# Values projected in the first stage, x and context loaded token-first in quarters, and constant products on TensorE around the first attention and at the end of top-k

## The edit

- x and the context lie token-first in memory; x comes in four transfers of four sequences, each with its own semaphore, and the statistics of a quarter start with it. Weights that are used late have a second semaphore, `later_loads`, which is waited for at the end of a1.
- The values of layer 1 are projected in the first block, 16 products in four banks and four ScalarE copies; the copy of the context, the product and the VectorE copy leave a1.
- `busy_array` multiplies two constants into a bank that nobody reads: 17 times at the end of a1, up to 32 times in the first six steps of the first attention, 14 and 16 times at the end of top-k.
- ScalarE's tables are loaded at the ends of blocks by `preload_act_table`.

```diff
+        def busy_array(out, n):
+            for _ in range(n):
+                nc.tensor.matmul(out[:, :], ones16, const16[:, 0:512], start=True, stop=True)
...
 # first block
-                sp.dma_start(x_all[:, :, :], d["x"].rearrange("b t d -> t b d")).then_inc(x_loaded, 16)
+                for q in range(4):
+                    sp.dma_start(x_all[:, 4 * q:4 * q + 4, :], d["x"][:, 4 * q:4 * q + 4, :]).then_inc(x_arrived[q], 16)
...
-                act.dma_start(context[:, :, :], d["context"].rearrange("b k d -> k b d")).then_inc(ctx_loaded, 16)
+                act.dma_start(context[:, :, :], d["context"]).then_inc(ctx_loaded, 16)
...
+                nc.scalar.preload_act_table(ACT.Sqrt)
...
                 batched_rstd(0, None, act, 2 * NB)
+                act.wait_ge(memory_set, 4)
+                for g in range(4):
+                    act.wait_ge(values1_projected, g + 1)
+                    nc.scalar.copy(values1[:, 4 * g:4 * g + 4, :, 0:DH1].rearrange("p b h e -> p (b h) e"),
+                                   bank[3 + g][0:CK, :].rearrange("p (n e) -> p n e", e=DH1)
+                                   ).then_inc(values1_copied, 1)
...
+                for g in range(4):
+                    for j in range(4):
+                        last = nc.tensor.matmul(bank[3 + g][0:CK, j * 128:(j + 1) * 128], context_t[:, 4 * g + j, :],
+                                                wkv1[:, 128:256], start=True, stop=True)
+                    last.then_inc(values1_projected, 1)
...
-                dve.wait_ge(x_loaded, 16)
-                for b in range(NB):
-                    nc.vector.bn_stats(bn[:, b, :], x_all[:, b, :]).then_inc(bn_done, 1)
+                for q in range(4):
+                    dve.wait_ge(x_arrived[q], 16)
+                    for b in range(4 * q, 4 * q + 4):
+                        nc.vector.bn_stats(bn[:, b, :], x_all[:, b, :]).then_inc(bn_done, 1)
+                    if q:
+                        dve.wait_ge(bn_done, 4 * q)
+                        for b in range(4 * q - 4, 4 * q):
+                            nc.vector.bn_aggr(moments[:, b, :], bn[:, b, :])
...
 # a1
-                        nc.gpsimd.tensor_copy(rawT[(u + 1) % 2], context_t[:, b, :]).then_inc(a1_rawT_ready, 1)
...
-                        nc.vector.tensor_copy(values1[:, b, :, 0:DH1], bank[6 + u][0:CK, 336:464].rearrange(
-                            "p (h e) -> p h e", h=H1)).then_inc(a1_values1_ready, 1)
...
-                        nc.tensor.matmul(bank[6 + u][0:CK, 336:464], rawT[u], wkv1[:, 128:256], start=True, stop=True
...
                 skewed(pe, NB, 4, step, unroll=2)
+                pe.wait_ge(later_loads, 16 * N_LATER[0])
+                busy_array(bank[0], 17)
...
 # a2, TensorE
+                FILL_SCORES, FILL_WEIGHTS = (5, 0, 3, 6, 6, 5), (0, 0, 0, 3, 4)
+                def fill(counts, i):
+                    if isinstance(i, int) and i < len(counts):
+                        busy_array(bank[7], counts[i])
                 def step(i, u):
                     other = (u + 1) % 2
+                    fill(FILL_SCORES, i)
...
                     b = i - 3
+                    fill(FILL_WEIGHTS, i)
...
 # end of top-k, TensorE
                 ranks(pe, equal, earlier, bank[2][:, 0:256]).then_inc(b3_equal_ranked, 1)
+                busy_array(bank[4], 14)
                 pe.wait_ge(b3_earlier_ready, 2)
                 ranks(pe, taken, earlier, bank[3][:, 0:256]).then_inc(b3_taken_ranked, 1)
+                busy_array(bank[4], 16)
```

More of the change, by code:

```diff
@@ L98, in load, with load_later @@
             N_LOADS[0] += 1
+        later_loads = sem("later_loads")
+        N_LATER = [0]
+        def load_later(eng, dst, src):
+            eng.dma_start(dst, src).then_inc(later_loads, 16)
+            N_LATER[0] += 1
         w_token = sb("w_token", [128, 384])
@@ L140, in build @@
         expert_w_loaded = [sem(f"expert_w_loaded_{slot}") for slot in range(SLOTS)]
-        x_loaded = sem("x_loaded")
+        x_arrived = [sem(f"x_arrived_{q}") for q in range(4)]
         ctx_loaded = sem("ctx_loaded")
@@ L182, in build @@
         keys1_ready = sem("keys1_ready")
+        values1_projected = sem("values1_projected")
+        values1_copied = sem("values1_copied")
         keys1_flat = keys1[:, :, :].rearrange("p b k -> p (b k)")
@@ L195, in _ @@
                 load(sp, bias_out[:, :], d["bias_out"].rearrange("(a n) -> a n", a=1).to_broadcast([128, 128]))
+                load_later(sp, shared_up[:, :, :], d["shared_up"])
+                load_later(sp, shared_down[:, :, :], d["shared_down"])
                 for m, name in enumerate(("w_gate", "w_up")):
-                    load(sp, wq4_in[:, m, :].rearrange("p (c i) -> p c i", c=NQ),
-                         d[name].rearrange("(c p) i -> p c i", p=128))
-                load(sp, wq4_in[:, 2, :], d["w_down"])
+                    load_later(sp, wq4_in[:, m, :].rearrange("p (c i) -> p c i", c=NQ),
+                               d[name].rearrange("(c p) i -> p c i", p=128))
+                load_later(sp, wq4_in[:, 2, :], d["w_down"])
                 for e in range(SLOTS):
@@ L204, in _ @@
             def _(act):
-                act.dma_start(context[:, :, :], d["context"].rearrange("b k d -> k b d")).then_inc(ctx_loaded, 16)
+                act.dma_start(context[:, :, :], d["context"]).then_inc(ctx_loaded, 16)
                 act.dma_start(context_t[:, :, :], d["context_t"]).then_inc(keys1_loaded, 16)
                 act.dma_start(wkv1[:, :], d["wkv1"]).then_inc(keys1_loaded, 16)
[L208 to L213, removed]
+                nc.scalar.preload_act_table(ACT.Sqrt)
                 load(act, mask_q8[:, :], d["mask_q"])
                 load(act, mask_k8[:, :], d["mask_k"].rearrange("(a n) -> a n", a=1))
+                load_later(act, const16[:, :], d["const16"])
+                load_later(act, gate_w[:, :], d["gate_w"])
+                load_later(act, patterns[:, :], d["patterns"])
+                load_later(act, wq1[:, :], d["wq1"])
                 for n in range(3):
@@ L247, in _ @@
                 dve.wait_ge(bn_done, 2 * NB)
-                for b in range(2 * NB):
+                for b in range(NB - 4, 2 * NB):
                     p = 128 if b < NB else CK
@@ L272, in build @@
         a1_cnT_ready = sem("a1_cnT_ready")
-        a1_rawT_ready = sem("a1_rawT_ready")
         a1_projected = sem("a1_projected")
@@ L276, in build @@
         a1_ctx_kv_ready = sem("a1_ctx_kv_ready")
-        a1_values1_ready = sem("a1_values1_ready")
         a1_squares_ready = sem("a1_squares_ready")
@@ L287, in build @@
         cnT = [view(stage, 1024 * p + 384, CK)[0:CD] for p in range(2)]
-        rawT = [view(stage, 1024 * p + 464, CK)[0:CD] for p in range(2)]
         squares = [view(stage, 1024 * p + 544, 4, DH0) for p in range(2)]
@@ L344, in _ @@
                 skewed(dve, NB, 4, step, unroll=2)
+                dve.wait_ge(later_loads, 16 * N_LATER[0])
                 dve.wait_ge(a1_norms_ready, 1)
@@ L380, in _ @@
                                      ).then_inc(a1_norms_ready, 1)
+                nc.scalar.preload_act_table(ACT.Exp)
             @block.tensor
@@ L399, in step @@
                             pe.wait_ge(a1_qkv_ready, b - 1)
-                            pe.wait_ge(a1_values1_ready, b - 1)
+                            pe.wait_ge(a1_ctx_kv_ready, b - 1)
                         nc.tensor.matmul(bank[4 + u][:, 0:384], lnT[u], w_token[:, :], start=True, stop=True)
                         pe.wait_ge(a1_cnT_ready, b + 1)
-                        nc.tensor.matmul(bank[6 + u][0:CK, 0:256], cnT[u], w_context[:, :], start=True, stop=True)
-                        pe.wait_ge(a1_rawT_ready, b + 1)
-                        nc.tensor.matmul(bank[6 + u][0:CK, 336:464], rawT[u], wkv1[:, 128:256], start=True, stop=True
+                        nc.tensor.matmul(bank[6 + u][0:CK, 0:256], cnT[u], w_context[:, :], start=True, stop=True
                                          ).then_inc(a1_projected, 1)
                 skewed(pe, NB, 4, step, unroll=2)
+                pe.wait_ge(later_loads, 16 * N_LATER[0])
+                busy_array(bank[0], 17)
         a2_q_normed = sem("a2_q_normed")
@@ L978, in build @@
         e_scattered = sem("e_scattered")
-        x_reloaded = [sem(f"x_reloaded_{q}") for q in range(4)]
         e_pool_turns = sem("e_pool_turns")
@@ L1006, in _ @@
                     sp.dma_start(x_all[:, 4 * q:4 * q + 4, :], d["sums"][q * QT:(q + 1) * QT].rearrange(
-                        "(b t) c -> t b c", b=4)).then_inc(x_reloaded[q], 16)
+                        "(b t) c -> t b c", b=4)).then_inc(x_arrived[q], 16)
             @block.gpsimd
@@ L1172, in _ @@
                                         ).then_inc(q4_ready, 1)
-        def busy_array(out, n):
-            for _ in range(n):
-                nc.tensor.matmul(out[:, :], ones16, const16[:, 0:512], start=True, stop=True)
         c_bn_done = sem("c_bn_done")
```

(5 more changed lines are left out.)

## The program it belongs to

```python
# layer 0: cross attention (2 heads of 64) over 77 context tokens and 128 latent tokens
ln  = layernorm(layernorm(x)) ; xn = layernorm(context)
q   = ln @ Wq.T
k,v = split(concat([xn @ Wkv.T, ln @ Wlkv.T]))       # 205 keys
a   = softmax(mask(rmsnorm(q) * rmsnorm(k) * scale))
x   = x + (a @ v) @ Wo.T + bo
# layer 0: 16 experts, each takes its 256 best tokens (top_k over 2048), plus a shared FFN
h      = layernorm(x) ; scores = softmax(h @ gate_w.T).T
w, idx = top_k(scores, 256)
x      = x + scatter_add(idx, w * expert(h[idx])) + shared(h)
# layer 1: attention with 16 heads of 8 over the same context; keys, values = context @ wkv1
x = x + attention1(layernorm(x), context)
# layer 1: quantised FFN
x = x + ffn(layernorm(x))
```

## The kernel as it stood

| | |
|---|---|
| measured time, median | 569.56 us |
| profiled execution | 569.62 us, span 567.8 us |
| mean granted TensorE clock | 0.791 |
| PE busy | 431.5 us (76%) |
| DVE busy | 354.2 us (62%) |
| ACT busy | 237.1 us (42%) |
| POOL busy | 157.7 us (28%) |
| loads until about 24 us | 286 GB/s in the first 20 us |

### Profiler output for the unedited kernel

The page is one execution under the profiler, slowest core; times in us unless marked ns, Lnnn a source line. Parts: engine busy times, 40 slices in busy tenths (PEclk is TensorE's granted clock), DMA queues, the critical chain, the costliest instruction groups (busy, mean ns, idle before and its releaser), DMA issues. The chain is left out here.

```text
span 567.8 us, 9669 instructions
## 1 busy us (share of the span) xinstructions
PE 431.5 (76%) x2741; PEld 308.8 (54%) x2741; DVE 354.2 (62%) x1268; ACT 237.1 (42%) x489; POOL 157.7 (28%) x219
## 2 busy tenths in 40 slices
PE   2496899999875575499999999049889884870657
PEld 1263466666563454378888888035666663320227
DVE  1698233333327878756767653467877866689992
ACT  1385453444442000022222222045877774689421
POOL 1165332221000000126777766401121210014200
PEclk9999555555556978589999999657999996895669
DMA  8600000000002001124555542220000000000002
GB/s 244 257 0 1 2 0 0 0 0 1 1 0 83 0 0 43 43 76 143 149 151 149 150 99 32 25 74 1 3 0 0 0 1 2 0 1 0 1 0 74
DMA packets 21092, 25.61 MB, mean 45 GB/s; under 512 B 3500, under 2 KB 17773, under 8 KB 21069
## 3 DMA queue, kind: packets, MB, share of 16 engines
q1 hardware_dynamic: 12960, 19.19, 10.3%
q0 software_dynamic: 5632, 4.46, 5.2%
q10 hardware_dynamic: 2477, 1.67, 1.1%
HBM read 19.94 MB, written 5.37 MB: 45 GB/s over the span
## 5 line engine op out<-in xcount | busy, mean ns | idle before, releaser
L1021 POOL DMA_INDIRECT stage<-rows,gather_list x32 | 31.7, 992 | 119.1 <-DVE gather_list L1158 113.8
L1061 PE MATMUL bank<-stage,gate_all 128*128 128x256 f32 x256 | 59.6, 387 | 0.5 <-ACT stage L1112 0.5
L1031 POOL DMA_INDIRECT sums<-stage,scatter_list x32 | 51.1, 1596 | 16.8 <-issue 16.0
L1061 PEld LDWEIGHTS bank<-stage,gate_all 128*128 128x128 f32 x256 | 48.7, 195 | 7.0 <-ACT stage L1112 0.9
L1126 DVE TENSOR_SCALAR onehot<-const,low 128x128 f16<-128x128 bf16 x256 | 44.5, 271 | 0.4 <-PEq L757 0.4
L1102 ACT ACTIVATE stage<-bank 128x512 f32<-128x512 f32 x32 | 19.1, 597 | 56.5 <-PE bank L1061 56.5
L1347 ACT COPY wT<-bank 77x512 f32<-77x512 f32 x64 | 33.0, 584 | 18.9 <-PE bank L1318 18.8
L1404 DVE TENSOR_REDUCE stage<-bank 128x4 f32<-128x308 f32 x64 | 28.8, 471 | 13.9 <-PE bank L1279 13.9
L1045 PE MATMUL bank<-gate_all,stage 128*128 128x128 f32 x256 | 35.6, 282 | 0.9 <-DVE stage L1120 0.8
L488 PE MATMUL bank<-stage 64*128 64x205 f32 x64 | 33.5, 626 | 2.1 <-ACT stage L547 1.6
L1318 PE MATMUL bank<-const,stage 128*77 128x128 f32 x256 | 34.5, 289 | 0.1
(11 more groups left out here) (244 smaller groups left out, 1003.1 us busy)
## 6 DMA issues: line engine op xcount, KB each, us to landing
gate_all<-in_expert_w SPq DMA_DIRECT2D x16, 768.0 KB, 4.5
rows<-rows_all SPq DMA_DIRECT2D x1, 1152.0 KB, 5.4
sums<-x_all SPq DMA_DIRECT2D x1, 1024.0 KB, 5.0
x_all<-sums SPq DMA_DIRECT2D x4, 256.0 KB, 3.4
out<-x_all SPq DMA_DIRECT2D x4, 256.0 KB, 2.3
stage<-rows,gather_list POOLq DMA_INDIRECT x32
sums<-stage,scatter_list POOLq DMA_INDIRECT x32
sig_all<-in_context ACTq DMA_DIRECT2D x1, 462.0 KB
```

Source lines behind the costliest of these rows:

```text
L1021: nc.gpsimd.indirect_dma_start(gathered[(u + 1) % 2][:, m, :], None, d["rows"], bass.IndirectOffsetOnAxis(gather_list[:, m:m + 1], 0)).the ...
L1031: nc.gpsimd.indirect_dma_start(d["sums"], bass.IndirectOffsetOnAxis(scatter_list[:, u, m:m + 1], 0), weighed[u][:, m, :], None, compute_op ...
L1061: last = nc.tensor.matmul(bank[1 + s + 2 * which][:, k * 256:(k + 1) * 256], w_slots[:, slot, which, c * 128:(c + 1) * 128], xT, start=Tru ...
```

## On the chip

New time over old: 0.936, so faster.

The changed kernel takes 534.4 us (median of four, 533.76 to 535.39) against 570.87 us before (569.51 to 572.82): a ratio of 0.936, 95% interval 0.932 to 0.940. The profiled span fell from 567.8 to 532.4 us, and the mean granted clock rose from 0.791 to 0.877.

What follows compares the result with a forecast made beforehand. Of the first 230 us, the first attention was taken to decide, bound by TensorE's own work at half clock. Gains of 36 + 3.5 + 3 + 2.5 + 1 = 46 us gave 523 us, range 510 to 545.

Steps and rivals of the forecast that it cites:

- The main cause: First attention: TensorE's clock held at 1.00 instead of 0.50 brings its 5.9 us a step to about 3.0.
- The products fill the idle stretch between projection and attention: Constant products fill TensorE's idle time before the first attention, and its first six steps, so the clock should hold.
- The attention keeps a full clock by itself: First attention: TensorE busy about 85% of the time, clock taken to hold as in the second attention, which has no fill.
- the 85% that the forecast took: First attention: share of time TensorE would be busy at full clock, much as in the second attention.
- the ring: First attention step: scores 1.3 us at full clock, two maxima and exponentials 1.6, query copy 0.37, signals; about 3.5 us.
- The term of the sum: First attention: 2.4 us less in some 14 full steps, 34 us; ramp and drain another 2 to 3; 36 summed.
- Quarters and fewer loads: First stage: statistics on quarters of x and fewer awaited loads save about 4 us, less four value copies; 3 summed.
- The values product leaves the projection stage: Projection stage: two passes of 0.28 us leave each of 16 steps; 3 to 4 us go, 3.5 summed.
- A warm clock: Expert stage, after top-k: starts 2 to 3 us earlier with a warmer clock; 2.5 summed.
- Early table loads: ScalarE table loads set early give about 1 us.
- The strongest way to the other side: Clock falls despite fill; 79 products at about 0.56 us, 44 us, half on path: some 585 us; slower by over 1%: 0.03.
- the rest, forecast at 3.5: Behind the attention: 2.5 us from the expert stage's earlier start and 1 us from table loads set early.

## Afterwards

### Why the prediction was right, and where it was off

The forecast was 523 us (510 to 545) by a gain of 46 us; measured were 534.4 us and 36.5. The main cause was named rightly: TensorE's clock in the first attention. Constant products keep it at 1.00 instead of 0.50, a step falls from 5.93 to 3.63 us, and the attention from 97.3 to 64.9 us. With the 49 products around the attention taken out of the changed kernel, the time is 565.24 us; with just 27 of them put into the kernel before, it is 540.93 us, where that kernel itself takes 569.5 to 573.3.

Point by point:

- *The products fill the idle stretch between projection and attention, in which the clock falls.* That is where the clock fell before, but it is not what the gain hangs on. With only that stretch filled (22 products) the clock held until 56 us, fell in the next wait of TensorE, and the kernel took 564.32 us. With only steps 2 to 5 filled (27 products) the clock fell ahead of the attention, rose again, and the kernel took 538.65 us. A single burst of ten in step 5 gave 539.06 us. What decides is that a burst of wide products inside the first steps raises the clock, and the steps behind it keep it; holding it all the way from the projection stage is worth a further 4 to 5 us, by one run each.
- *The attention keeps a full clock by itself, as the second attention does.* Right: after the burst it stayed at 1.00 for some 50 us. TensorE was busier than the 85% that the forecast took: 94% from 74 to 110 us, some 3.4 us of a step and not 3.0, so the ring is only 0.2 us longer than TensorE's own work. The likeness with the second attention goes only so far: that one, in the kernel before, falls to 0.50 for 7 us in its first steps and rises again by its own products, which the first attention at half clock did not do while its pipeline was full. Kernel before:

```profile
392.00:396.00 4.00, 4.00 (x26) 3.18 (x29) 1.49 (x4) 2.75 (x5) 0.48 (x2) 0.56 0.00 0
396.00:400.00 4.00, 4.00 (x56) 3.12 (x56) 3.52 (x9) 3.28 (x7) 1.00 (x2) 1.00 0.00 0
```

- *A step is then set by the ring of scores, maxima, exponentials and query copy, 3.5 us.* Right in kind, 3.63 us in size, with scores to maxima at 1.56 us where 1.3 was taken (the scores of the fifth sequence start at 70.14 us, those of the 16th at 110.09, 11 steps later). The term of the sum was mis-sized by its count: 14 full steps and 2.4 us each were taken, 34 us. In fact only the last 12 of the 15 intervals between scores had the full 5.93 us, and they give 2.3 us each, 27.6 us. The first three were short already before the change (4.5 to 5.4 us, TensorE waiting in them), and after it two of them are stretched by the products themselves (4.28 and 4.98 us, where 3.6 would do): together they give 1.7 us. The drain gives 3.2. That is 32.5 instead of 36.
- *Quarters and fewer loads start the projection stage 3 us sooner.* It was 1.9. The statistics do begin 5.4 us sooner, but the four value copies hold ScalarE, and with it the end of the block, 1.06 us longer than VectorE needs. Even that is not firm: in the five other runs with this first block the stage started between 20.0 and 22.3 us (before: 22.0), latest where the sixteen values products ahead of those copies were slow.
- *The values product leaves the projection stage, 3.5 us.* It was 2.5 up to the first scores. From its start to the end of its last projection the stage took 29.6 us before and 27.3 after, where the clock fell to 0.50 for 3.4 us at its start. In the three runs with the same stage but without that fall it took 25.6 us, so the forecast saving is there; but in just these three it started late, at 21.2 to 22.3 us. TensorE is no longer quite full in it (23.0 of 24 us busy from 24 to 48 us, before 24.0).
- *A warm clock lets the expert stage start 2.5 us sooner.* This step failed. The products end at 193 us with the clock at 1.00, TensorE then waits 3.2 us for the one-hot rows, the clock falls before 197 us, and the first expert starts at 0.50 as before. The products only held the block open: from the end of top-k to the second expert's up-products 1.9 us were lost, and with the 30 products at the end of top-k left out that stretch was as short as before the change. The kernel's time without them, 534.95 us (533.33 to 536.06), can't be told apart from 534.4.
- *Early table loads, 1 us.* Nothing shows: behind the first experts the kernel lost another 0.7 us. No run took the table loads alone.
- *The strongest way to the other side: the clock falls in spite of the products, which then cost some 0.56 us each, 585 us in all.* With the products in the idle stretch alone the clock did fall, and nothing was lost by it: 564.32 us, against 565.24 with none around the attention. Six products at half clock took 2.60 us, 0.43 each.

The 32.5 us of the attention and the 4.4 ahead of it make 36.9; the rest, forecast at 3.5, came to -1.5.

The Trainium skill, in "TensorE: Matmul & The Clock Gate" under "What's actually happening", says that the throttled state is the default and that activity releases it. The fall in a wait and the rise in a burst agree with that. The trace adds a limit: in the kernel before, the first attention ran from 68 to 148 us at 0.50 with TensorE shown busy without a gap, so a busy row in a profile is no sign that the clock will rise.

### What to carry to other kernels

A stage that shows TensorE fully busy at half clock may be stuck there and not need more work taken out: a few wide constant products, put where its pipeline is just full, can raise the clock, and the stage may then keep it. Test one burst before filling every gap; here ten products gave 26 of the 31 us that 49 gave. A fill whose clock is lost in the next wait gains nothing: 22 products ahead of the attention left the time where it was without any (564.32 and 565.24 us). At the end of a block that others wait for it has a cost: 16 products held VectorE's next work back by 1.3 us.

### What the runs showed that was not expected

First, the same attention has two lasting states. At 0.50 it shows no idle TensorE once its first steps are over, and the clock does not rise before its drain; at 1.00 TensorE is idle for about 6% of the time and the clock is not lowered. Why its own products do not raise the clock, as those of the second attention do, was not tried. The products that raised it were of one kind only (128 by 128 by 512, bf16); whether narrower ones would do is open too.

Second, the row of the granted clock says 1.00 from the start of every run, and the lengths of the products contradict it, in the kernel before up to about 27 us. The same product takes 0.42 us there at a stated 1.00, and 0.27 us a little later; in after it takes 0.42 us at a stated 0.50 and 0.27 us at 1.00. Kernel before, then after:

```profile
26.36 0.42 PE L391 MATMUL bank<-const,stage 128*128 128x128 f32 x1
...
28.15 0.27 PE L391 MATMUL bank<-const,stage 128*128 128x128 f32 x1
```

```profile
23.05 0.42 PE L415 MATMUL bank<-const,stage 128*128 128x128 f32 x1
...
26.96 0.27 PE L415 MATMUL bank<-const,stage 128*128 128x128 f32 x1
```

So the kernel before ran the first 4 us or so of its projection stage at half clock, and the mean granted clocks, 0.791 and 0.877, count such stretches as full. In after, products had their full-clock length when the stage began (0.28 us at 20.79), and the clock fell there. Windows of one us:

```profile
19.00:20.00 1.00, 0.10 (x1) 0.00 (x0) 0.03 (x1) 0.59 (x2) 0.00 (x0) 1.00 1.02 418
...
22.00:23.00 1.00, 1.00 (x4) 0.51 (x3) 0.00 (x0) 0.14 (x1) 0.13 (x1) 0.65 1.02 418
23.00:24.00 1.00, 1.00 (x4) 0.74 (x3) 0.70 (x3) 0.70 (x2) 0.00 (x0) 0.50 0.60 246
```

TensorE was busy from 11 to 19 us, waited 1.5 us, and the clock was at 0.50 from 22.3 to 25.7 us. This does not come with the code: of the six runs that share these instructions three show the fall (after, only the idle stretch filled, the burst of ten) and three do not, with the same wait of 1.5 us. What they differ in ahead of it is when the values products get fast, all at a stated 1.00: after needs 3.69 us for them, and the run with only steps 2 to 5 filled, which has no fall, 5.69 us.

```profile
15.41 3.69 PE L254 MATMUL bank<-wkv,context_t 96*77 96x128 f32 x32
```

```profile
15.61 5.69 PE L254 MATMUL bank<-wkv,context_t 96*77 96x128 f32 x32
```

Why the clock rose earlier in some runs than in others is open.
